# Dynamic filter stage: nine-tap convolution, logits one tile ahead, and a new split of the sums between VectorE and GpSimd

### What does this kernel compute?

```python
mag, phase = jnp.abs(fft) + 1e-08, jnp.angle(fft)          # (8, 64, 256, 129)
h = conv2d(jnp.concatenate([mag, phase], 1), fgn1_w, fgn1_b, 'SAME', groups=C)   # 3x3, one group per channel
h = jax.nn.gelu(h, approximate=False)
filters = conv2d(h, fgn2_w, fgn2_b, 'VALID')               # 1x1, 64 -> 2 * 64 * 9
mag_f, phase_f = jnp.split(filters, 2, axis=1)
mag_f = jax.nn.softmax(mag_f.reshape(B, C, 9, Hf, Wf), axis=2)
phase_f = jax.nn.softmax(phase_f.reshape(B, C, 9, Hf, Wf), axis=2)
fm = jnp.sum(unfold_k(mag) * mag_f, axis=2)                # nine shifted copies, zero-padded
fp = jnp.sum(unfold_k(phase) * phase_f, axis=2)
fc = jax.lax.complex(fm * jnp.cos(fp), fm * jnp.sin(fp))
```

### Which lines change?

A tile has 168 elements instead of 170; the number of tiles stays the same. The convolution was done for two tiles at once, with twelve shifts at a stride of two and both parities in 128 output columns; now it has nine taps, each once for either tile of the pair, with 64 output columns at a stride of one. TensorE computes the logits of the next tile before it subtracts the maximum of the present one, and the convolution follows the subtraction. VectorE multiplies into a tile of its own, `products`, and adds the nine weights by one reduction over the taps. GpSimd adds the products alone, and takes over the four multiplications per chunk that divide and turn the result. The loop has three chunks in its body, so that the window's place is a constant.

```diff
@@ -20,7 +20,7 @@
 
 
 PW = KW + 2
-TILE = 170
+TILE = 168
 TILES = 10
 CHUNK = TILE * TILES
 CHUNKS = -(-S * PW // CHUNK)
...
@@ -871,13 +864,14 @@
 
         sums = m.sb("df_sums", [P, 2, 2 * CHUNK])
         turned = m.sb("df_turned", [P, CHUNK])
-        terms = [m.sb(f"df_terms{t}", [P, 2, TAPS, TILE]) for t in range(2)]
-        partial = [m.sb(f"df_partial{t}", [P, 2, 4, TILE]) for t in range(2)]
+        terms = [m.sb(f"df_terms{t}", [P, TAPS, TILE]) for t in range(2)]
+        products = [m.sb(f"df_products{t}", [P, TAPS, TILE]) for t in range(2)]
+        partial = m.sb("df_partial", [P, 4, TILE])
         largest = [m.sb(f"df_largest{t}", [P, TILE], BF16) for t in range(2)]
         group_of = m.sb("df_group_of", [P, C])
         conv_taps = m.sb("df_conv_taps", [P, TAPS])
 
-        conv_w = m.sb("df_conv_w", [P, 3, 4, 2, C])
+        conv_w = m.sb("df_conv_w", [P, TAPS, C])
         conv_b = m.sb("df_conv_b", [P, 1])
         filter_w = m.sb("df_filter_w", [C + 1, TAPS, P])
         neg_identity32 = m.sb("df_neg_identity32", [P, P])
...
@@ -902,21 +898,23 @@
         def schedule(eng, tile_step, between, after):
 
 
-            def chunk(n, first=False, left=2):
+            def chunk(n, slot, first=False, left=2):
 
                 for it in range(STEPS):
                     steps_left = left * STEPS + STEPS - 1 - it
                     for t in range(2):
-                        tile_step(n, it, t, steps_left)
+                        tile_step(n, slot, it, t, steps_left)
                         if t == 1:
                             after(n, it, left)
                         if not first:
                             between(n - 1, it * 2 + t)
-            chunk(0, first=True)
-            with eng.Fori(1, N - 2) as n:
-                chunk(n)
-            chunk(N - 2, left=1)
-            chunk(N - 1, left=0)
+            whole = (N - 3) // 3 * 3
+            chunk(0, 0, first=True)
+            with eng.Fori(0, whole // 3) as i:
+                for ahead in range(1, 4):
+                    chunk(i * 3 + ahead, ahead % 3)
+            for n in range(whole + 1, N):
+                chunk(n, n % 3, left=min(2, N - 1 - n))
             for tile in range(TILES):
                 between(N - 1, tile)
 
...
@@ -970,43 +968,45 @@
                 pe.wait_ge(prepared, 2)
                 pe.wait_ge(ones_set, 1)
 
-                def convolve(n, it, t):
+                def convolve(n, slot, it, t):
 
                     if t == 0:
                         pe.wait_ge(loaded, n * 32 + 32)
                         pe.wait_ge(conv_copied, n * STEPS * 2 + (it * 2 + 2))
-                    for shift in range(t * 6, t * 6 + 6):
-                        window = n % 3 * WIN + at(it, 0) + (shift // 4 * PW + shift % 4)
-                        ins = pe.matmul(ps_conv[:, 0:TILE], conv_w[:, shift // 4, shift % 4, :, :],
-                                        plane[:, bass.ds(window, TILE, 2)], start=(shift == 0), stop=(shift == 11))
+                    for tap in range(5) if t == 0 else range(5, TAPS):
+                        for half in range(2):
+                            window = slot * WIN + at(it, half) + tap // 3 * PW + tap % 3
+                            ins = pe.matmul(ps_conv[half * C:half * C + C, 0:TILE], conv_w[:, tap, :],
+                                            plane[:, window:window + TILE], start=(tap == 0), stop=(tap == TAPS - 1))
                     if t == 1:
                         ins.then_inc(conv_mm, 1)
 
-                def tile_step(n, it, t, steps_left):
-                    T = tile_of(n, it, t)
+                def weigh(n, it, t):
                     pe.wait_ge(activated, n * 2 + (1 + (it >= LEAD)))
-                    pe.wait_ge(exped, T + 1)
+                    pe.wait_ge(exped, tile_of(n, it, t) + 1)
                     for tap in range(TAPS):
                         ins = pe.matmul(ps_logit[t][:, tap // 3, tap % 3 * TILE:tap % 3 * TILE + TILE],
                                         filter_w[:, tap, :], hidden[:, bass.ds(n % 2 * CHUNK + at(it, t), TILE)],
                                         start=(tap % 3 == 0), stop=False, skip_group_check=True)
                     ins.then_inc(logit_mm, 1)
-                    if steps_left >= AHEAD:
-                        convolve(n + (it + AHEAD) // STEPS, (it + AHEAD) % STEPS, t)
-                    pe.wait_ge(max_done, T + 1)
+                def tile_step(n, slot, it, t, steps_left):
+                    if steps_left or not t:
+                        weigh(n + (it * 2 + t + 1) // TILES, (it * 2 + t + 1) % TILES // 2, 1 - t)
+                    pe.wait_ge(max_done, tile_of(n, it, t) + 1)
                     for b in range(3):
                         ins = pe.matmul(ps_logit[t][:, b, 0:T3], neg_identity[:, :],
                                         largest[t][:, :].unsqueeze(1).to_broadcast([P, 3, TILE]),
                                         start=False, stop=True, skip_group_check=True)
                     ins.then_inc(shifted, 1)
+                    if steps_left >= AHEAD:
+                        further = (it + AHEAD) // STEPS
+                        convolve(n + further, (slot + further) % 3, (it + AHEAD) % STEPS, t)
 
                 for step in range(AHEAD):
                     for t in range(2):
-                        convolve(step // STEPS, step % STEPS, t)
+                        convolve(step // STEPS, step // STEPS, step % STEPS, t)
+                weigh(0, 0, 0)
                 schedule(pe, tile_step, nothing, nothing)
 
             @block.scalar
@@ -1019,21 +1019,22 @@
                 def copy_conv(n, it):
 
                     act.wait_ge(conv_mm, n * STEPS + (it + 1))
-                    for odd in range(2):
-                        act.activation(hidden[0:C, bass.ds(n % 2 * CHUNK + (it * (2 * TILE) + odd), TILE, 2)],
-                                       ps_conv[odd * C:odd * C + C, 0:TILE],
-                                       ACT.Identity, bias=conv_b[odd * C:odd * C + C, 0:1]).then_inc(conv_copied, 1)
+                    for half in range(2):
+                        act.activation(hidden[0:C, bass.ds(n % 2 * CHUNK + at(it, half), TILE)],
+                                       ps_conv[half * C:half * C + C, 0:TILE],
+                                       ACT.Identity, bias=conv_b[half * C:half * C + C, 0:1]).then_inc(conv_copied, 1)
 
                 def activate(n, lo, hi):
                     h = hidden[0:C, bass.ds(n % 2 * CHUNK + lo * 2 * TILE, (hi - lo) * 2 * TILE)]
                     act.activation(h, h, ACT.Gelu).then_inc(activated, 1)
 
-                def tile_step(n, it, t, steps_left):
+                def tile_step(n, slot, it, t, steps_left):
                     T = tile_of(n, it, t)
-                    act.wait_ge(sum_done, T + 1)
+                    act.wait_ge(weight_summed, T + 1)
                     act.wait_ge(shifted, T + 1)
-                    act.activation(terms[t][:, 0, :, :].rearrange("p (b c) q -> p b (c q)", b=3), logits(t),
+                    act.activation(terms[t][:, :, :].rearrange("p (b c) q -> p b (c q)", b=3), logits(t),
                                    ACT.Exp).then_inc(exped, 1)
                     if steps_left >= AHEAD and t:
                         copy_conv(n + (it + AHEAD) // STEPS, (it + AHEAD) % STEPS)
 
@@ -1042,7 +1043,7 @@
                     if tile == 1:
 
                         w = sums[:, 0, bass.ds(base, CHUNK)]
-                        act.wait_ge(sum_done, n * TILES + (TILES + 2))
+                        act.wait_ge(weight_summed, n * TILES + (TILES + 2))
                         act.activation(w, w, ACT.Ln).then_inc(log_taken, 1)
                         act.wait_ge(log_taken, n + 1)
                         act.sem_inc(log_seen, 1)
...
@@ -1080,45 +1082,56 @@
             def _(pool):
                 pool.memset(hidden[C:C + 1, :], 1.0).then_inc(ones_set, 1)
                 pool.sem_inc(sum_done, 2)
-                def tile_step(n, it, t, steps_left):
+                pool.sem_inc(divided, 1)
+                pool.sem_inc(result_done, 1)
+                def tile_step(n, slot, it, t, steps_left):
                     T = tile_of(n, it, t)
-                    w, acc = terms[t], partial[t]
-                    pool.wait_ge(exped, T + 3)
-                    pool.wait_ge(sum_done, T + 1)
-                    pool.tensor_tensor(acc[:, 0, :, :], w[:, 0, 0:4, :], w[:, 0, 4:8, :], ALU.add).then_inc(sum_step, 1)
+                    p = products[t]
+                    pool.wait_ge(multiplied, T + 2)
+                    pool.wait_ge(sum_done, T + 2)
+                    pool.tensor_tensor(partial[:, :, :], p[:, 0:4, :], p[:, 4:8, :], ALU.add).then_inc(sum_step, 1)
                     pool.wait_ge(sum_step, T * 3 + 1)
-                    pool.wait_ge(halved, T + 1)
-                    pool.tensor_tensor(acc[:, :, 0:2, :], acc[:, :, 0:2, :], acc[:, :, 2:4, :], ALU.add).then_inc(sum_step, 1)
```

(86 more changed lines are left out.)

### What did one profiled run look like?

How to read it: one execution, slowest core, us unless ns; L and a number is a source line. 1 busy time by engine, 2 the same in 40 slices (tenths; PEclk the granted TensorE clock), 3 DMA queues, 4 the chain that set the end, 5 groups by cost and what they waited for, 6 DMA issues and landing times. The chain is left out here.

```text
span 23179.5 us, 306876 instructions
## 1 busy us (share of the span) xinstructions
PE 18594.6 (80%) x97878; PEld 14523.6 (63%) x97878; DVE 16314.2 (70%) x14764; ACT 11104.8 (48%) x12668; POOL 13920.3 (60%) x7436
## 2 busy tenths in 40 slices
PE   1766667888887888887788878788888879998998
PEld 0333336777776777777777777777777769994333
DVE  7999993444447888888888888888888872224444
ACT  1666664555553444444444444444444442226776
POOL 0444441111117999999999999999999980002222
PEclk9888888999998888888888888888888879999999
DMA  6333333333331000000000000000000005554444
GB/s 259 135 130 129 130 136 83 81 79 76 81 79 31 23 26 26 24 25 26 26 23 26 26 24 24 26 26 23 26 26 23 26 22 150 149 151 181 181 184 170
DMA packets 985471, 1789.73 MB, mean 77 GB/s; under 512 B 47889, under 2 KB 835985, under 8 KB 878674
## 3 DMA queue, kind: packets, MB, share of 16 engines
q1 hardware_dynamic: 528722, 1114.86, 15.0%
q10 hardware_dynamic: 456704, 674.29, 9.6%
HBM read 972.48 MB, written 816.48 MB: 77 GB/s over the span
## 5 line engine op out<-in xcount | busy, mean ns | idle before, releaser
L982 PE MATMUL df_ps_conv<-df_plane,df_conv_w 128*128 (+1 forms) x19200 | 4202.7, 381 | 2062.1 <-ACT df_hidden L1023 2007.7
L1035 ACT ACTIVATE df_terms<-df_ps_logit 128x1530 f32<-128x1530 f32 x1600 | 2314.6, 1447 | 6622.4 <-POOL df_sums L1098 6193.6
L982 PEld LDWEIGHTS df_ps_conv<-df_plane,df_conv_w 128*128 128x128 f32 x19200 | 3809.2, 239 | 2251.9 <-issue 2245.1
L993 PEld LDWEIGHTS df_ps_logit<-df_hidden,df_filter_w 65*128 65x128 f32 x28800 | 4427.4, 195 | 339.0 <-issue 150.9
L993 PE MATMUL df_ps_logit<-df_hidden,df_filter_w 65*128 (+1 forms) x28800 | 4542.4, 313 | 3.3 <-ACT df_hidden L1029 3.3
L1126 DVE TENSOR_REDUCE df_largest<-df_ps_logit 128x170 bf16<-128x1530 f32 x1600 | 2792.6, 1745 | 1704.3 <-PE df_ps_logit L993 1698.2
L1093 POOL TENSOR_TENSOR df_partial<-df_partial 128x680 f32<-128x680 f32 x1600 | 3574.8, 2234 | 203.4 <-DVE df_partial L1143 83.9
L1139 DVE TENSOR_TENSOR df_terms<-df_terms,df_plane 128x1530 f32<-128x1530 f32 x1600 | 3446.8, 2154 | 180.8 <-ACT df_terms L1035 176.0
L1090 POOL TENSOR_TENSOR df_partial<-df_terms 128x680 f32<-128x680 f32 x1600 | 3231.7, 2020 | 50.9 <-ACT df_terms L1035 50.9
L1426 POOL TENSOR_TENSOR ff_x<-ff_y,ff_x 128x512 f32<-128x512 f32 x512 | 645.2, 1271 | 3390.8 <-DMA ff_x<-image_scratch 1853.9
L1143 DVE TENSOR_TENSOR df_partial<-df_terms 128x680 f32<-128x680 f32 x1600 | 2621.8, 1639 | 55.1
(11 more groups left out here) (175 smaller groups left out, 29786.1 us busy)
## 6 DMA issues: line engine op xcount, KB each, us to landing
df_plane<-polar_scratch SPq DMA_DIRECT2D x320, 491.0 KB, 5.7
filtered_scratch<-df_turned SPq DMA_DIRECT2D x320, 425.0 KB, 4.7
st_x<-in_x SPq DMA_DIRECT2D x64, 2048.0 KB, 7.4
sc_x<-in_x SPq DMA_DIRECT2D x128, 1024.0 KB, 4.7
y_scratch<-sc_y ACTq DMA_DIRECT2D x128, 1024.0 KB, 3.9
xn_scratch<-sc_xn ACTq DMA_DIRECT2D x128, 1024.0 KB, 3.9
fs_x<-xn_scratch SPq DMA_DIRECT2D x256, 512.0 KB, 4.6
image_scratch<-is_image ACTq DMA_DIRECT2D x256, 512.0 KB, 3.5
```

The source lines that it names most:

```text
L982: ins = pe.matmul(ps_conv[:, 0:TILE], conv_w[:, shift // 4, shift % 4, :, :], plane[:, bass.ds(window, TILE, 2)], start=(shift == 0), stop ...
L993: ins = pe.matmul(ps_logit[t][:, tap // 3, tap % 3 * TILE:tap % 3 * TILE + TILE], filter_w[:, tap, :], hidden[:, bass.ds(n % 2 * CHUNK + a ...
L1035: act.activation(terms[t][:, 0, :, :].rearrange("p (b c) q -> p b (c q)", b=3), logits(t), ACT.Exp).then_inc(exped, 1)
```

### How fast was the old version?

| | |
|---|---|
| median of three executions | 23,178.94 us (23,178.89 to 23,179.11) |
| the profiled execution, span | 23,179.5 us |
| TensorE busy | 18,594.6 us (80%) |
| VectorE busy | 16,314.2 us (70%) |
| ScalarE busy | 11,104.8 us (48%) |
| GpSimd busy | 13,920.3 us (60%) |
| the stage of the diff | 7,079 to 19,117 us |

### What was expected?

GpSimd was taken to bound the old kernel, TensorE the new: 2.9 + 2.73 + 0.81, 6.4 us a tile, taken as 6.45 us, so 10,320 us for the stage and 21,420 us in all, range 20,650 to 22,250 us.

### Did it help?

New time over old: 0.9603, so faster.

The changed kernel takes 22,266.4 us (median, 22,248.7 to 22,275.8) beside 23,179.0 us for the kernel before in the same comparison. The ratio is 0.9603, 95% interval 0.9591 to 0.9615: 913 us faster, about half of the 1,759 us that were forecast; the time is 16 us above the upper end of the forecast range. The profiled execution has a span of 22,265.4 us.

A forecast was written before the change was run, and what follows sets the result against it.

The forecast's parts named there:

- What bounded the kernel before: In this stage GpSimd was said to set the pace, busy 11,394 of 12,038 us, its additions slowed by VectorE's SBUF reads.
- the forecast of 4.0 to 5.9 us: GpSimd's time a tile after the change: 5.9 us at 3.5 ns an element with contention, 4.0 us at 2.4 ns undisturbed.
- VectorE's need of 5.75 us a tile: VectorE's sum after the change: 1.72 + 2.15 + 1.72 us and 0.16 us of clamp, the reduction taken about as long as the maximum.
- The term for the maximum: VectorE's maximum over the logits, put at 1.72 us a tile in its sum of 5.75 us.
- TensorE as the new bound at 6.4 us a tile: TensorE's sum after the change: 2.9 us for 18 convolution passes, 2.73 us for logits, 0.81 us for the subtraction.
- That the overlap was possible: Two 64-column halves of a tap might overlap on TensorE; then VectorE or GpSimd paces, about 6 us a tile, some 20,750 us.
- TensorE's wait for the maximum: TensorE's waits for VectorE's maximum were to be taken away by computing the logits one tile ahead; no size given.
- The way to a slower kernel: Strided SBUF reduction fights GpSimd; it and the product reach 3 us, VectorE 7.9 us a tile, some 23,750 us; slower: chance 0.06.
- That little waiting is left: In the stage's loop few handovers were said to remain, so 6.45 us a tile was taken beside TensorE's need of 6.4 us.

### Why was the prediction half right?

The forecast was a gain of 1,759 us; the gain was 913 us. The main cause of the difference is one term: VectorE's reduction over the nine weights lasts 3.01 us and not 1.72 us, and VectorE has become the engine without pauses, busy for 10,995 us of a stage of 11,079 us. With the same number of elements summed from consecutive addresses the reduction took 1.72 us and the kernel 21,352.6 us, with a ratio of 0.9192 to the kernel before where the change itself has 0.9603: 910 to 950 us of the time after lie in the stride (914 us by the times, 0.041 of 23,179 us by the ratios).

**What bounded the kernel before: right in the main.** It was said that GpSimd sets the pace, with additions slowed by VectorE's reads of SBUF, and that the exponential waits for its sums. GpSimd was busy for 11,394 of 12,038 us, and from 12,000 to 16,000 us the exponential waited 2,090 us for it:

```profile
L1035 ACT ACTIVATE df_terms<-df_ps_logit 128x1530 f32<-128x1530 f32 x533 | 771.1, 1447 | 2196.4 <-POOL df_sums L1098 2090.4 <-PE df_ps_logit L1002 106.0
```

In the changed kernel, without the weight half of the additions, the 672-element addition takes 1.62 us where the one of 680 elements took 2.23 us, and GpSimd needs 4.4 us a tile (7,095 us / 1,600), within the forecast of 4.0 to 5.9 us. The addition now runs beside the reduction, which reads SBUF as well, and is not slowed: a read of SBUF by VectorE is not by itself what slows it. That the gain comes from here is read from these busy times; no run made this part of the change alone.

**VectorE's need of 5.75 us a tile: wrong, by one term.** This is the step that failed: the reduction was priced like the maximum, "about as long as the maximum, 1.75 us". The maximum reads PSUM, with the same stride of 672 bytes within each three of the nine weights, at 1.14 ns an element (1,723 ns / 1,512). The reduction reads SBUF at 1.99 ns an element (3,013 ns / 1,512). A maximum over the same SBUF operand took 3.01 us, a sum of 840 elements at the same stride 1.68 us, and a sum of 1,512 consecutive ones 1.72 us, so the step between elements in SBUF sets the price. The term for the maximum held, at 1.72 us. The product has a mean of 2.24 us, with 2.15 us forecast, but by luck: the multiplications moved to GpSimd now slow it, as told below. With 0.12 us for the clamp the durations add up to 7.09 us; the tile takes 6.92 us, as an instruction's record can begin about 0.1 us before the record ahead of it ends (the product starts at 14,007.84 us, the maximum that started at 14,006.20 us lasts 1.74 us).

The Trainium skill's page "SBUF — State Buffer" (section on Door 1, the DMA port swizzle) says that SBUF has lines of 16 bytes and that each access that crosses to a new line pays a penalty. By this rule every element at a step of 672 bytes pays, and the trace agrees: 1.99 ns an element against 1.14 ns for consecutive ones (1,716 ns / 1,512). No run tried a smaller step, so the length of a line is not shown here.

**TensorE as the new bound at 6.4 us a tile: wrong.** The nine-tap convolution was priced at 18 passes of 0.165 us, 2.9 us a tile (a pass is one of the two instructions that a float32 matmul shows as). The sums were a little off: 18 times 0.165 us is 2.97 us, and 6.45 us a tile would give 21,460 us and not the 21,420 us put down. A pass takes 0.083 us, and a tile 1.5 us, since the two halves of 64 output columns alternate and overlap; with the halves computed one after the other a pass took 0.154 us and a tile 2.78 us. In stretches with a granted clock of 1.00 TensorE needs 2.83 us for the logits, 0.81 us for the subtraction and 1.5 us for the convolution, 5.1 us a tile. That the overlap was possible had been said, with 20,750 us beside it, but the forecast went without it. It made no difference to the time: without the overlap the kernel took 22,273 us, so the overlap is off the path that sets the end. TensorE's wait for the maximum, which was to go away, is there too, 277 us of 4,000 (87 us before), as VectorE sets the pace.

The Trainium skill's page "TensorE: Matmul & The Clock Gate" (Part 3, packing small matmuls) says that matmuls which fill only part of the array can run concurrently when they lie in different tiles of it. The trace agrees: 0.083 us a pass when alternated, 0.154 us when not.

**The way to a slower kernel: the size came true in part, the reason did not.** It was feared that the strided reduction fights with GpSimd and that both it and the product go to 3 us. The reduction went to 3.0 us, but by its stride alone: it took 2.96 to 3.07 us in all 1,600 tiles, and GpSimd's additions beside it stayed at 1.62 us.

```profile
L1157 DVE TENSOR_REDUCE df_sums<-df_terms x1600: 2961/3012/3073, 7117.1 to 18178.0; 128x1512 f32 x173, 128x168 f32<-128x1512 f32 x5
```

The product's mean of 2.24 us hides two groups, as its shortest, middle and longest of 1,600 show:

```profile
L1153 DVE TENSOR_TENSOR df_products<-df_terms,df_plane x1600: 1697/1735/3090, 7115.5 to 18176.1; 128x1512 f32<-128x1512 f32 x178
```

From 12,000 to 16,000 us 231 of 578 products took 3.03 us on average, and every one of them began while one of the four multiplications that the change moved to GpSimd was running; the other 347 took 1.73 us. That is 0.52 us a tile of VectorE's time. In the kernel before the four multiplications took VectorE 0.76 us a tile (118.7 + 102.5 + 96.8 + 87.9 us for 533 tiles), so about two thirds of what the move freed is lost again. What the stage would gain if the two did not meet was not tried.

The Trainium skill's page "SBUF — State Buffer" (section on who interferes with whom) says that on this chip a reduction of VectorE never contends with GpSimd, while a VectorE operation with two SBUF inputs contends with a GpSimd instruction that reads SBUF. The trace agrees: GpSimd's addition beside the reduction took 1.61 us, while the product took 1.74 us alone and 3.05 us where it began during a multiplication of GpSimd, as the timeline of the changed kernel shows:

```profile
14019.76 1.95 POOL L1117 TENSOR_TENSOR df_turned<-df_turned,df_sums 128x840 f32<-128x840 f32 x1
14020.25 3.05 DVE L1153 TENSOR_TENSOR df_products<-df_terms,df_plane 128x1512 f32<-128x1512 f32 x1
```

The multiplication ends at 14,021.71 us, and the product 1.59 us after that.

**That little waiting is left, and the pace is the sum of one engine: right for this kernel, wrong for a cheaper reduction.** In the changed kernel VectorE sits idle for 19 us in 4,000 us, and the 532.9 us that it sat idle before its maximum are gone, as the logits come one tile ahead. With the nine weights summed from consecutive addresses, the reduction at 1.72 us, the kernel came out at 21,353 us, 70 us from the forecast of 21,420 us. That is luck: TensorE, which was to set the pace, has pauses there (5.54 us busy of 6.36 us a tile), and VectorE waits 269 of 4,000 us for the multiplications given to GpSimd, 182 us for the exponential and 93 us for the logits. Of the 2,080 us that the shorter reduction frees (1.30 us in 1,600 tiles) 910 to 950 us reach the end. Which wait takes the rest is open.

### What carries over to other kernels?

Price a VectorE operation by its operand's place and stride, and not by the number of elements alone: a row of the same operation over PSUM says little about a strided read of SBUF, which here cost 1.75 times as much. Where work moves from a bounding engine to another, add up the receiving engine once with each new term at its worst row: at the 2.4 ns an element of VectorE's own addition in the kernel before (1,631 ns for 680), VectorE's sum would have been 7.7 us a tile, above TensorE's 6.4 us. Look at the shortest and longest of a group beside its mean: the product's mean stayed near its old value while four in ten took 1.75 times as long as the rest. And before a shorter instruction is called worth its full time, ask what its engine will wait for next.

### What did the runs show that had not been expected?

A VectorE reduction over SBUF with 672 bytes between the elements takes 1.99 ns an element, over PSUM with the same step 1.14 ns. Two matmul streams with 64 output columns each took 0.083 us a pass when alternated and 0.154 us one after the other. A VectorE product of two SBUF operands that began during a GpSimd multiplication took 3.03 us on average, and 1.73 us otherwise. TensorE's granted clock was 0.84 over the stage of the changed kernel, with TensorE busy for 85% of it, and 0.96 in the run with the halves apart, where it was busy for 94%; neither changed the time, as VectorE set the pace. The forward FFT stage, which the diff does not touch, ended 43 us later in the profiled execution after (the filter's first load was issued at 7,068 us instead of 7,025 us), and 30 to 43 us later in those of the four other runs; why is open, and it takes back a small part of the 959 us that the stage itself became shorter.
